# First attention: scores six steps ahead, shifts turned one step sooner

**Trace summary.** How to read it: one execution, slowest core, us unless ns; L and a number is a source line. 1 busy time by engine, 2 the same in 40 slices (tenths; PEclk the granted TensorE clock), 3 DMA queues, 4 the chain that set the end, 5 groups by cost and what they waited for, 6 DMA issues and landing times.

```text
span 894.7 us, 14838 instructions
## 1 busy us (share of the span) xinstructions
PE 843.6 (94%) x4976; PEld 566.3 (63%) x4976; DVE 576.9 (64%) x1949; ACT 421.2 (47%) x1049; POOL 155.0 (17%) x206
## 2 busy tenths in 40 slices
PE   6889989899799999999999999998999999999996
PEld 4545545455366777777777778885666666874553
DVE  3788797988775454445445543226888888356775
ACT  2466565646642444444444443004787778232221
POOL 1000112111557500000000000111444342110001
PEclk9999999999999999999999999999999999999997
DMA  8600000000030001001001000003000000000000
GB/s 276 272 2 2 1 2 1 2 1 25 0 130 18 19 19 35 18 18 35 18 18 34 19 0 1 0 1 118 1 1 0 0 0 1 1 0 1 12 12 23
DMA packets 9182, 25.44 MB, mean 28 GB/s; under 512 B 1872, under 2 KB 4560, under 8 KB 8496
## 3 DMA queue, kind: packets, MB, share of 16 engines
q1 hardware_dynamic: 9136, 24.83, 8.0%
HBM read 23.78 MB, written 1.05 MB: 28 GB/s over the span
## 4 chain that ended last, share of the span: by engine, by line
PE 76%; DVE 18%; issue 3%; ACT 1%; DMA 1%; SPq 0%; POOL 0%; DVEq 0%; POOLq 0%; ACTq 0%
PE bank L1270 12%; PE bank L1754 8%; PE bank L1276 6%; PE bank L1320 6%; DVE rope_t L756 5%; PE bank L1496 5%; PE bank L547 4%; PE bank L1569 3%; PE bank L1553 3%; PE bank L1308 3%; PE bank L1562 3%; PE bank L1294 3%; PE bank L1483 2%; PE bank L1300 2%; PE bank L912 2%
## 5 line engine op out<-in xcount | busy, mean ns | idle before, releaser
L1270 PE MATMUL bank<-xT,wD 128*128 128x512 f32 x256 | 120.1, 593 | 1.1 <-ACT att L1367 1.1
L756 DVE TENSOR_REDUCE rope_t<-bank 128x2 f32<-128x512 f32 x128 | 83.1, 684 | 26.7 <-PE bank L539 26.7
L713 ACT ACTIVATE att<-bank 128x1024 f32<-128x1024 f32 x64 | 65.6, 1024 | 65.6 <-PE bank L547 65.6
L1434 DVE COPY big<-bank 128x256 f32 (+1 forms) x64 | 27.2, 425 | 103.4 <-PE bank L1309 103.2
L1374 ACT ACTIVATE E<-E,nmax 128x128 f32<-128x128 f32 (+1 forms) x128 | 57.1, 447 | 77.4 <-DVE nmax L1417 77.4
L297 POOL TENSOR_SCALAR vareps<-mv 128x1 f32<-128x1 f32 x32 | 8.8, 274 | 435.3 <-DVE mv L277 346.6
L1754 PE MATMUL bank<-big,xT 128*128 128x512 f32 x160 | 72.6, 596 | 0.0
L1270 PEld LDWEIGHTS bank<-xT,wD 128*128 128x128 f32 x256 | 46.2, 190 | 34.4 <-issue 31.6
L1390 ACT COPY PT<-bank 128x384 f32<-128x384 f32 x64 | 30.6, 478 | 78.2 <-PE bank L1300 78.2
L1496 PE MATMUL bank<-keys,att 128*128 128x256 f32 x256 | 66.0, 380 | 0.0
L547 PE MATMUL bank<-E,PT 32*128 32x256 f32 x352 | 50.7, 402 | 14.6 <-DVE rope_t L756 8.7
(11 more groups left out here) (248 smaller groups left out, 1865.3 us busy)
## 6 DMA issues: line engine op xcount, KB each, us to landing
wD<-in_wD SPq DMA_DIRECT2D x16, 384.0 KB, 3.0
big<-in_wF SPq DMA_DIRECT2D x1, 2560.0 KB, 9.1
big<-in_woE SPq DMA_DIRECT2D x1, 2048.0 KB, 19.0
woD<-in_woD SPq DMA_DIRECT2D x1, 2048.0 KB, 8.6
woD<-in_ctxtok SPq DMA_DIRECT2D x2, 512.0 KB, 6.3
big<-in_ctxT SPq DMA_DIRECT2D x1, 1024.0 KB, 12.0
xtok<-in_xtok SPq DMA_DIRECT2D x1, 1024.0 KB, 17.8
out<-xtok SPq DMA_DIRECT2D x8, 128.0 KB, 1.7
```

The lines of the kernel that those rows point to most:

```text
L713: act.activation(et(r, kt)[:, pair * 1024:(pair + 1) * 1024], bank2[2][:, :], ACT.Exp).then_inc(S["a_ex"], 1)
L756: dve.tensor_reduce(mpad[r % 2][qt].rearrange("p (i d) -> p i d", d=HD0)[:, 2 * m:2 * m + 2, 0], bank[s_bank(n, jj)].rearrange("p (i n) -> ...
L1270: ins = pe.matmul(bk[:, :], wD[par][:, c % 2, k, :], xT[:, k, (c // 2) * 512:(c // 2) * 512 + 512], start=(k == 0), stop=(k == KD - 1))
```

**Old kernel.**

- time, median of 3: 895.9 us (893.99 to 896.18)
- profiled execution, time: 896.45 us
- its span, granted TensorE clock: 894.7 us, 0.993
- busy over the span: PE, DVE, ACT, POOL: 94%, 64%, 47%, 17%
- DVE busy in 40 to 180 us, seven windows of 20 us: 17.71, 17.73, 15.11, 18.09, 17.34, 15.90, 18.92 us
- PE busy in the same windows: 17.35, 17.09, 19.15, 17.24, 17.74, 17.61, 18.02 us
- ACT busy in the same windows: 13.69, 12.36, 12.20, 11.66, 13.64, 11.03, 14.63 us

**Computes.**

```python
def _L0_attn_ref(x, q1_w, k1_w, q2_w, k2_w, v_w, o_w, lambda_param):
    q1 = _heads(x @ q1_w.T, B, S)
    ...
    attn1 = jax.nn.softmax(jnp.einsum('bhqd,bhkd->bhqk', q1, k1) / scale, axis=-1)
    attn2 = jax.nn.softmax(jnp.einsum('bhqd,bhkd->bhqk', q2, k2) / scale, axis=-1)
    lam = lambda_param.reshape(1, NUM_HEADS, 1, 1)
    out = jnp.einsum('bhqk,bhkd->bhqd', attn1 - lam * attn2, v)
    out = out.transpose(0, 2, 1, 3).reshape(B, S, D_MODEL)
    return out @ o_w.T
...
x = _layernorm(x + _L0_attn_ref(x, ...), axis=-1)
x = _layernorm(x + _L0_xattn_ref(x, ctx_2048), axis=-1)
x = _layernorm(x + _L0_ffn_ref(x, ...), axis=-1)
x = _layernorm(x + _L1_attn_ref(x, ...), axis=-1)
x = _layernorm(x + _L1_xattn_ref(x, ctx_2048, itok_BxS_0_1023, ...), axis=-1)
x = _layernorm(x + _L1_ffn_ref(x, ...), axis=-1)
```

**Modification.** The scores stand six steps ahead of the shifted products instead of five. For the two still to use different halves of the rows, the scores (and their maxima) take the pairs of heads in the other order. `shift_turn(r + 1)` moves from k = 3 to k = 2, behind `output(r - 1, 1)`. On VectorE `augment(r + 1)` stands ahead of both half maxima of its step and no longer between them. One more set of scores is made ahead of the loop.

```diff
--- before.py
+++ after.py
@@ -471,7 +471,7 @@
 
         ROUNDS = NGRP * BATCH
         STEPS = 4 * ROUNDS
-        LEAD = 5
+        LEAD = 6
 
         def a_loop(eng, body):
 
@@ -533,7 +533,7 @@
 
             def score_mm(n, jj, w):
 
-                r, qt, pair = n // 4, n % 4 // 2, n % 2
+                r, qt, pair = n // 4, n % 4 // 2, (n + 1) % 2
                 j = 2 * pair + jj
                 rows = slice(32 * j, 32 * j + 32)
                 return pe.matmul(bank[s_bank(n, jj)][:, (1 - w) * SEQ:(2 - w) * SEQ], QM[r % 3][rows, w, qt * P:(qt + 1) * P],
@@ -577,6 +577,14 @@
                     ins = pe.matmul(bank[7][32 * j:32 * j + 32, :], VO[:, 2 * b + kt, GRP * g + j, :],
                                     et(r, kt)[:, j * 512:(j + 1) * 512], start=(kt == 0), stop=(kt == 1))
                 ins.then_inc(S["a_o"], 1)
+
+            def score_alone(n):
+
+                score_wait(n)
+                for w in range(2):
+                    for jj in range(2):
+                        ins = score_mm(n, jj, w)
+                ins.then_inc(S["a_s"], 2)
 
             def scores(n):
 
@@ -600,14 +608,11 @@
             pe.wait_ge(S["a_vs"], 2)
             values(0, 1)
             values(1, 1)
-            score_wait(4)
-            for w in range(2):
-                for jj in range(2):
-                    ins = score_mm(4, jj, w)
-            ins.then_inc(S["a_s"], 2)
+            score_alone(4)
             pe.wait_ge(S["a_init"], 2)
             pe.wait_ge(S["a_vs"], 4)
             shift_turn(0)
+            score_alone(5)
 
             for t in range(STEPS):
                 r, k = t // 4, t % 4
@@ -626,11 +631,12 @@
                                 last_s.then_inc(S["a_s"], 1)
                 if k < 2 and r + 2 < ROUNDS:
                     project(r + 2, k)
-                if k == 2 and r >= 1:
-                    output(r - 1, 1)
-                if k == 3:
+                if k == 2:
+                    if r >= 1:
+                        output(r - 1, 1)
                     if r + 1 < ROUNDS:
                         shift_turn(r + 1)
+                if k == 3:
                     output(r, 0)
                 if t in (10, 20):
                     quant_w_pe(pe, t // 10 - 1)
@@ -751,7 +757,7 @@
         def attn0_dve(dve):
             def half_max(n, jj):
 
-                r, qt, m = n // 4, n % 4 // 2, 2 * (n % 2) + jj
+                r, qt, m = n // 4, n % 4 // 2, 2 * ((n + 1) % 2) + jj
                 dve.wait_ge(S["a_s"], 2 * n + jj + 1)
                 dve.tensor_reduce(mpad[r % 2][qt].rearrange("p (i d) -> p i d", d=HD0)[:, 2 * m:2 * m + 2, 0],
                                   bank[s_bank(n, jj)].rearrange("p (i n) -> p i n", i=2),
@@ -792,22 +798,22 @@
                 dve.transpose(oT[:, g * TOK + b * SEQ:g * TOK + (b + 1) * SEQ], rope_t[:, 1280:1536]).then_inc(S["a_ot"], 1)
 
             dve.wait_ge(S["a_init"], 1)
-            for n in range(LEAD - 1):
+            for n in range(GRP):
                 row_max(n)
                 if n == 1:
                     scale_w_dve(dve)
+            half_max(GRP, 0)
             augment(0)
+            half_max(GRP, 1)
             dve.wait_ge(S["ld_A"], 48)
             dve.tensor_scalar(neglam[:, :], neglam[:, :], -1.0, None, ALU.mult).then_inc(S["k_neg"], 1)
             row_max(LEAD - 1)
             for t in range(STEPS):
                 r, k = t // 4, t % 4
-                if t + LEAD < STEPS:
-                    half_max(t + LEAD, 0)
                 if k == 3 and r + 1 < ROUNDS:
                     augment(r + 1)
                 if t + LEAD < STEPS:
-                    half_max(t + LEAD, 1)
+                    row_max(t + LEAD)
                 if k == 0 and r >= 2:
                     sums(r - 2)
                 if k == 1 and r >= 2:
```

**Forecast.** It took the TensorE-ScalarE circle of shifted products, scores and exp to bound plain rounds. 5 x 0.85 - 9 x 0.4 gave about +0.7 us, plus about 1 us at the start: 897.5 us, range 890 to 904.

**Effect.** New time over old: 1.0061, so slower.

| | before | after |
|---|---|---|
| median of 5 runs each | 895.9 us (893.99 to 896.18) | 900.94 us (899.63 to 902.28) |
| ratio to before | | 1.0061, 95% interval 1.0049 to 1.0072 |
| profiled execution, its span, granted clock | 896.45, 894.7 us, 0.993 | 900.89, 899.1 us, 0.995 |
| exp of step 0 of round 1 to the last exp of the loop | 40.57 to 206.88 us: 166.31 | 40.40 to 211.26 us: 170.86 |
| last exp to the end of the span | 687.82 us | 687.84 us |

The change makes the kernel 5 us slower. The first exp of the loop starts at 29.14 us before and at 29.23 after, and the last at 206.88 and 211.26, so the loop lies earlier than the 45 to 220 us given for it above. All that the traces differ by (4.4 us of span) lies in it; what follows it takes the same time.

A forecast was written before the change was run, and what follows sets the result against it.

The forecast's parts named there:

- The wait, predicted at 1.02 us a plain round: Step two, TensorE: scores six steps ahead wait for the next keys' eviction on ScalarE, adding all 1.02 us in plain rounds.
- The excess of the augmentation: Step three to next step zero: TensorE's wait for half maxima and augmentation goes, saving 0.37 us in a plain round.
- The transposes behind the output product: Step two, TensorE: two transposes now stand behind another output product, by estimate 0.2 us more.
- Roughly 5 of 14 rounds as plain: Loop rounds where nothing else delays step two: each grows by 1.02 + 0.2 - 0.37 = 0.85 us.
- 9 x 0.4: Rounds where VectorE's backlog or mixing products already delay step two: keys done in time, each gains 0.4 to 0.5 us.
- About 1 us more at the start: Loop start: the first loop step waits for a further half maximum, about 1 us more.
- The other side, 890 us: VectorE, busy 86% of the loop, paces nearly all rounds: keys' wait hidden, 0.4 to 0.5 us saved in each of 15.

**Why the prediction held in its range, and was short in size.**

The words used below: a step is the shifted products and scores on TensorE and the exp on ScalarE, which waits for them; a round has the steps zero to three, and there are 16 rounds. The scores need the keys that ScalarE evicts behind the exp of step one. The augmentation is VectorE's addition of the turned maxima, once a round, for the next round's step zero. A half maximum is VectorE's reduction of half a set of scores; it frees their bank.

**The cause of the loss.** The change made the kernel 5.0 us slower (895.9 to 900.94, ratio 1.0061), mainly because TensorE waits in step two of ten of the sixteen rounds for the eviction of the next keys on ScalarE, which scores six steps ahead need one step sooner than scores five steps ahead. That wait alone, put into the old kernel, cost 5.7 us; the changed kernel without that eviction from round 1 on was only 1.0 us above the old one. The prediction named this wait as what stands against the gain. It gave 897.5 us, 890 to 904, with 0.36 for slower and 0.38 for no difference: the time lies in the range, 3.4 us above the forecast, and the loss is three times the 1.65 us that its terms add up to. The range was wide enough for a gain as for this loss, so that the time lies in it says little; the mechanism was right.

**The wait, predicted at 1.02 us a plain round: right, a little short.** The interval from the exp of step one to that of step two went from 2.33 to 3.52 us, 1.19 more. The two evictions take 1.02 us, and the other 0.17 is the release: TensorE began 0.25 us after the keys' eviction ended, but 0.09 us after an exp.

**The excess of the augmentation, predicted to go with 0.37 us in a plain round: right in two of five.** The interval from step three to the next step zero fell from 2.71 to 2.34 us in rounds 4 and 5. With turn and augmentation put back it was 2.71 again. In rounds 1, 8 and 12, which grew as well, it fell by 0.02 to 0.03 us only.

**The transposes behind the output product, estimated at 0.2 us: 0.11 us** (2.34 to 2.45 from step two to three). Where the turn was put back, it was 2.34.

**"Roughly 5 of 14 rounds as plain" at 0.85 us each: right in number, a little short in size.** Rounds 1, 4, 5, 8 and 12 grew by 4.88 us, 0.98 each.

**"9 x 0.4" of gain in the other rounds: this is the step that failed.** The nine (2, 3, 6, 7, 9, 10, 11, 13, 14) gained 0.33 us together and not 3.6, and round 14 alone has 0.34 of it. With -0.33 in its place the predicted sum of 0.65 would have been 3.9, and with the start term of about 1 us 4.9. Two things were missed. First, four of these rounds (7, 9, 11, 13) do wait for the keys (1.18 to 1.19 us more from step one to step two). Most of it, but not all, falls into a delay that VectorE's backlog made one step later anyway. In round 7 the interval from step two to three fell from 3.36 to 2.45 us, 0.91, and that from step three to zero from 2.71 to 2.49; the round grew by 0.06. In round 9 they fell by 0.99 and 0.38, and it shrank by 0.19. What the earlier turn gave was spent on the rest of the wait. Second, in rounds 3, 6 and 10, where VectorE's queue sets the pace up to the next step zero, the handshake with the augmentation cannot be saved by putting it in front. In round 2 the interval from step three to zero did fall by 0.29 us, and that from two to three rose by 0.27. The chain of waits of the kernel before, up to step zero of round 9:

```profile
122.33 1.27 DVE rope_t L756 x2
123.60 0.53 DVE xtok L1039 x2
...
124.15 0.43 DVE resid L1043
...
124.61 0.44 DVE bnst L1045
...
125.07 0.18 DVE mv L1047
125.25 0.58 DVE rope_t L756
125.83 0.79 DVE E L769 x2
...
126.67 0.48 PE bank L547
```

And of the kernel after, the same step:

```profile
126.20 1.29 DVE rope_t L762 x2
127.48 0.53 DVE xtok L1045 x2
...
128.03 0.44 DVE resid L1049
...
128.49 0.44 DVE bnst L1051
...
128.96 0.18 DVE mv L1053
129.14 0.76 DVE E L775 x2
129.90 0.61 DVE rope_t L762
...
130.65 0.45 PE bank L547
```

The augmentation (0.79, 0.76) and the half maximum (0.58, 0.61) only changed places. Before, TensorE waited for the augmentation, with the half maximum ahead of it; after, for the half maximum that releases the bank of the next scores, with the augmentation ahead of it. It is 4.34 us before and 4.45 after, and the interval from step three to zero is 3.20 and 3.17. This is the end of round 8, one of the five that grew. The ends of rounds 3, 6 and 10, three of the nine, read the same: in round 6 augmentation and half maximum are 0.79 and 0.57 us before and 0.76 and 0.61 after, in the other order, and the interval is 3.21 and 3.19. The Trainium skill, page "Perfetto Trace Analysis", section "Optimization Strategy", says to find the gaps on the engine one optimizes for and what blocks it there; this pair of traces agrees and adds that what released one gap stood in a queue with the next one to release it.

**"About 1 us more at the start", for a further half maximum ahead of the first loop step: right.** Counted from the end of TensorE's products of the values, the first loop step began after 3.15 us before and after 4.00 with the change, 0.85 more. The first exps hide it (29.14 and 29.23 us): before, those products ended 0.50 us later (24.52 against 24.02), and the first step took 1.47 us against 1.21, at a granted clock of 0.57 at 28 to 32 us against 1.00.

**What the sum left out.** Round 0 waits for its keys as well: from step one to step two it took 2.33 us before and 3.52 after. Yet it reads 11.43 us before and 11.17 after, since with the low clock the interval from the first exp to the second was 3.49 us before, 1.15 longer than after. That the corrected sum of 4.9 comes so near the measured 5.0 is therefore in part luck: it lacks both this wait and the clock, and in these two traces they offset each other.

**The other side, 890 us, if VectorE's pace hid the wait in nearly all rounds and 0.4 to 0.5 us were saved in each:** the wait was hidden but for 0.2 to 0.3 us in rounds 7, 9, 11 and 13, and did not arise in 2, 3, 6, 10 and 14. The saving is not general either. In the changed kernel without the keys' eviction from round 1 on, only rounds 4, 5, 9, 13 and 14 were shorter than before, by 0.25 to 0.37 us; the other nine lay between 0.02 us shorter and 0.09 longer.

**What stays open.** The changed kernel without the keys' eviction has a loop 1.1 us shorter from round 1 on, which the later start and the wait of round 0 use up; its median is 1.0 us above before. How much of this 1.0 us is the start and how much the clock there differs between executions is not known, so the worth of the rest of the change is known only to be within about 1 us of nothing. Whether shifted products placed ahead of the wait for the keys would hide it was not tried.

**What to carry to other kernels.**

A longer lead moves every input of the early work forward, not only the one that was looked at: for each operand, find the step in which it is made and the step that now needs it, and put the eviction behind which it stands into the circle. An order change on a busy engine gains only where the consumer doesn't also wait for what was put second: sum the queue up to the later of the two releases, before and after. And when a wait is added to rounds with different limits, judge each round by itself, since an average hides that five of them pay and nine do not.

**What the hardware showed that was not expected.**

Cutting the keys' eviction from 256 to 16 columns (128 partitions, from PSUM, scale and bias per partition) took one of them from 0.56 us to 0.36 us (medians); two in a row took 1.02 and 0.62 us. So 240 columns are worth 0.20 us, and by estimate from these two 0.35 us do not depend on the columns. The Trainium skill, page "ScalarE: Activation LUTs", section "Rules for kernel authors", gives about 0.3 us for each ACTIVATE whose bias is an operand with one value per partition, and 0.83 ns for an element. The slope agrees with these runs (0.20 us over 240); the fixed part is 0.35 here, where the scale is such an operand too.

At the start, the granted clock of TensorE differed in the profiles of before and after. Stretch 28 to 32 us: its length, then busy times of PE, PEld, DVE, ACT and POOL, the granted clock, DMA share and GB/s; before:

```profile
28.00:32.00 4.00, 4.00 (x32) 2.48 (x28) 1.42 (x3) 1.86 (x3) 0.00 (x0) 0.57 0.98 418
```

after:

```profile
28.00:32.00 4.00, 3.85 (x39) 2.73 (x40) 2.24 (x4) 2.29 (x4) 0.00 (x0) 1.00 0.97 410
```

A share of 1.00 is the full clock, 2.4 GHz, and 0.50 is half of it; 0.57 is a stretch with mostly the half clock. Over the seven traces of this case the clock there was 0.50 to 0.61 in four, with 3.49 to 4.04 us from the first exp to the second, and 1.00 in three, with 2.33 to 2.34 us. Ahead of it, at 24 to 28 us, TensorE was busy for 2.27 of 4 us in the kernel before and for 2.59 in the one after. The kernel that has the lead and the order of the pairs changed, but turn and augmentation as before, issues the same work as the changed one up to there; it had 2.56 us there and a clock of 0.50 behind it. What sets the clock here is not settled by these traces.
